# Summing the cells of layer 1: three slots in place of two, and the third bf16 part made ahead of the next one-hot

## What was changed

`sum_pass` gets three slots (`DEEP`) where it had two: the waits that guard a slot reach three units back. The one-hots move from the scratch area to `msg_all`, which this stage did not use. VectorE's order in a round becomes `lo`, `mark`, `left` (before: `mark`, `left`, `lo`), and ScalarE's `mid` moves one round back. The row numbers that `mark` compares with are copied once to PSUM as float32 (`bank[6]`) and read from there. The loop's body grows from 14 units to 42, since slots and buffers are chosen by constants.

```diff
--- before.py
+++ after.py
@@ -64,7 +64,8 @@
 WHOLE = 1.5 * 2.0 ** 23
 CUT = 7
 UNITS = TILES * TILES // CUT
-PER = 2 * CUT
+DEEP = 3
+PER = 2 * DEEP * CUT
 LAST = N_EDGES // GE
 LAST_P = (N_EDGES - LAST * GE) // SUB
 assert TILES % CUT == 0 and (N_EDGES - LAST * GE) % SUB == 0 and GROUPS - LAST <= SLOTS
@@ -241,9 +242,9 @@
     cell_buf = [parts_all[:, b * TILES * ROW:(b + 1) * TILES * ROW] for b in range(2)]
     msum = acc[:, NPAD - TILES * D:]
     HOTW, SPW = CUT * P // 2, CUT * 3 * D // 2
-    hot_n = [scratch[:, b * HOTW:(b + 1) * HOTW].bitcast(BF16) for b in range(2)]
-    three = [scratch[:, 2 * HOTW + b * SPW:2 * HOTW + (b + 1) * SPW].bitcast(BF16) for b in range(2)]
-    rem = [scratch[:, 2 * HOTW + 2 * SPW + b * CUT * D:2 * HOTW + 2 * SPW + (b + 1) * CUT * D] for b in range(2)]
+    hot_n = [msg_all[:, s * HOTW:(s + 1) * HOTW].bitcast(BF16) for s in range(DEEP)]
+    three = [scratch[:, s * SPW:(s + 1) * SPW].bitcast(BF16) for s in range(DEEP)]
+    rem = [scratch[:, DEEP * SPW + s * CUT * D:DEEP * SPW + (s + 1) * CUT * D] for s in range(DEEP)]
 
     w_pq = [sb(f"w_pq{l}", [D + 1, 2 * HID]) for l in (0, 2, 3)]
     w_pq = {0: w_pq[0], 2: w_pq[1], 3: w_pq[2]}
@@ -1621,13 +1622,16 @@
     def sum_pass():
 
         cell_in = [Tally(sem(f"m_cell_in{b}")) for b in range(2)]
-        hot_ready, hi_ready, rem_ready, mid_ready, three_ready, seg_done, out_done = (
+        hot_ready, hi_ready, rem_ready, mid_ready, three_ready, seg_done, out_done, iota_out = (
             Tally(sem(f"m_{n}")) for n in ("hot_ready", "hi_ready", "rem_ready", "mid_ready", "three_ready",
-                                           "seg_done", "out_done"))
+                                           "seg_done", "out_done", "iota_out"))
 
         def unit(k, i):
 
-            return i * PER + k, i * 2 + k // CUT, k % CUT, k // CUT % 2, k % 2
+            return i * PER + k, i * 2 * DEEP + k // CUT, k % CUT, k // CUT % 2, k % DEEP
+
+        def cells_in(eng, k, i):
+            cell_in[k // CUT % 2].wait(eng, 16 * (i * DEEP + k // CUT // 2 + 1))
 
         def m_of(b, u):
             return cell_buf[b][:, u * CUT * ROW:(u + 1) * CUT * ROW].rearrange("p (t w) -> p t w", w=ROW)[:, :, 0:D]
@@ -1656,18 +1660,18 @@
             def _(dve):
                 def mark(k, i):
                     n, c, u, b, s = unit(k, i)
-                    cell_in[b].wait(dve, 16 * (i + 1))
-                    seg_done.wait(dve, n - 1)
+                    cells_in(dve, k, i)
+                    seg_done.wait(dve, n - DEEP + 1)
                     of = cell_buf[b].bitcast(BF16)[:, u * CUT * 2 * ROW:(u + 1) * CUT * 2 * ROW]\
                         .rearrange("p (t w) -> p t w", w=2 * ROW)[:, :, 2 * D:2 * D + 1]
                     nc.vector.tensor_tensor(hot_n[s].rearrange("p (t n) -> p t n", n=P), of.to_broadcast((P, CUT, P)),
-                                            iota_n[:, None, :].to_broadcast((P, CUT, P)), ALU.is_equal)\
+                                            bank[6][:, None, 0:P].to_broadcast((P, CUT, P)), ALU.is_equal)\
                         .then_inc(hot_ready.sem, 1)
 
                 def left(k, i):
                     n, c, u, b, s = unit(k, i)
                     hi_ready.wait(dve, n + 1)
-                    three_ready.wait(dve, n - 1)
+                    three_ready.wait(dve, n - DEEP + 1)
                     nc.vector.tensor_tensor(rem3(s), m_of(b, u), part(s, 0), ALU.subtract).then_inc(rem_ready.sem, 1)
 
                 def lo(k, i):
@@ -1683,15 +1687,17 @@
                                                 bank[b][:, 0:3 * D].rearrange("p (k d) -> p d k", k=3), AX.X, ALU.add)\
                             .then_inc(out_done.sem, 1)
 
-                over(dve, [(0, mark), (0, left), (1, lo), (3, result)], PER, UNITS, 1)
+                nc.vector.tensor_copy(bank[6][:, 0:P], iota_n[:, :]).then_inc(iota_out.sem, 1)
+                iota_out.wait(dve, 1)
+                over(dve, [(1, lo), (0, mark), (0, left), (3, result)], PER, UNITS, 1)
                 out_done.wait(dve, TILES)
 
             @block.scalar
             def _(act):
                 def hi(k, i):
                     n, c, u, b, s = unit(k, i)
-                    cell_in[b].wait(act, 16 * (i + 1))
-                    seg_done.wait(act, n - 1)
+                    cells_in(act, k, i)
+                    seg_done.wait(act, n - DEEP + 1)
                     nc.scalar.activation(part(s, 0), m_of(b, u), ACT.Copy).then_inc(hi_ready.sem, 1)
 
                 def mid(k, i):
@@ -1699,7 +1705,7 @@
                     rem_ready.wait(act, n + 1)
                     nc.scalar.activation(part(s, 1), rem3(s), ACT.Copy).then_inc(mid_ready.sem, 1)
 
-                over(act, [(0, hi), (0, mid)], PER, UNITS, 1)
+                over(act, [(0, hi), (1, mid)], PER, UNITS, 1)
 
             @block.gpsimd
             def _(pool):
```

## The program it belongs to

```python
def _L1_gnn_ref(x, edge_index, edge_attr, W1, b1, ln_g, ln_b, W2, b2, eps):
    row, col = (edge_index[0], edge_index[1])      # row = src, col = dst (sorted)
    message = jax.nn.relu(x[col] + edge_attr)      # (200000, 64)
    message_reduce = jax.ops.segment_sum(message, row, num_segments=x.shape[0])
    h = (1.0 + eps) * x + jax.nn.relu(message_reduce)
    ...

h = jnp.maximum(_layernorm(x, axis=-1), 0.0)
x = x + _L1_gnn_ref(h, edge_index, edge_attr_64, ...)
```

## The kernel as it stood

| | |
|---|---|
| median of 3 runs | 9932.27 us (9926.38 to 9932.74) |
| the profiled execution | 9927.25 us |
| its span in the profile | 9925.5 us |
| busy in the whole span: PE, DVE, ACT, POOL | 6311.6, 4947.0, 2322.8, 5991.6 us |
| `sum_pass`: first one-hot starts, last one-hot starts | 4197.4, 5458.7 us |
| 4190 to 5470 us: PE, DVE, ACT, POOL busy | 439.1, 755.7, 396.6, 1.1 us |
| granted TensorE clock there | 0.50 (1.2 GHz) |
| DMA there: share of the engines, GB/s | 0.17, 63 |
| load of one result tile's cells (1592.5 KB) | 6.6 us from issue to landing |

### One profiled run, no edit

One profiled execution on the slowest core, in us unless ns is written; L12 is line 12 of the kernel. 1 busy time (PEld: TensorE's weight loads), 2 busy tenths in 40 slices (PEclk: granted clock), 3 DMA queues, 4 the chain that ended last, 5 costly groups with the idle time before them and its releaser, 6 DMA issues. The chain is left out here.

```text
span 9925.5 us, 163910 instructions
## 1 busy us (share of the span) xinstructions
PE 6311.6 (64%) x33017; PEld 5418.7 (55%) x33017; DVE 4947.0 (50%) x12841; ACT 2322.8 (23%) x5687; POOL 5991.6 (60%) x6299
## 2 busy tenths in 40 slices
PE   5888888875555555433333655555557777777773
PEld 4777777764444444322222555555555566666661
DVE  4333333345555555555555322222222677777775
ACT  1111111114333333333333200000001233333330
POOL 3777777747777777600000377777774677777770
PEclk9999999985555555555555555555555555555555
DMA  3444444432222222211111111111111223222220
GB/s 101 125 122 122 124 122 124 123 80 68 67 67 67 67 67 67 65 66 63 62 66 53 30 41 41 41 41 41 41 41 37 82 83 83 82 83 83 82 83 10
DMA packets 725154, 722.53 MB, mean 73 GB/s; under 512 B 396209, under 2 KB 542662, under 8 KB 718798
## 3 DMA queue, kind: packets, MB, share of 16 engines
q1 hardware_dynamic: 473648, 329.43, 11.9%
q0 software_dynamic: 200608, 310.11, 11.5%
q10 hardware_dynamic: 50830, 82.24, 2.7%
HBM read 569.81 MB, written 151.97 MB: 73 GB/s over the span
## 5 line engine op out<-in xcount | busy, mean ns | idle before, releaser
L1077 POOL DMA_INDIRECT work<-p_tab,idx x4704 | 4459.4, 948 | 1749.2 <-issue 1429.1
L1113 PE MATMUL bank<-rows,stack_all 64*128 64x128 f32 (+1 forms) x9408 | 2391.5, 432 | 1545.3 <-DVE stack_all L1247 1542.5
L1113 PEld LDWEIGHTS bank<-rows,stack_all 64*128 64x128 f32 (+1 forms) x9408 | 2090.0, 324 | 1763.8 <-DVE stack_all L1247 1041.9
L1266 DVE TENSOR_TENSOR work<-work,bank 128x512 f32<-128x512 f32 (+1 forms) x1176 | 703.7, 598 | 2550.2 <-DMA work<-p_tab,idx 2549.9
L1511 POOL DMA_INDIRECT cells<-msg_all,idx_e x1564 | 1497.3, 957 | 550.7 <-issue 474.8
L1127 PE MATMUL bank<-onehot,msg_all 128*128 128x32 f32 (+2 forms) x9408 | 1592.3, 333 | 20.3 <-DVE onehot L1330 8.9
L1127 PEld LDWEIGHTS bank<-onehot,msg_all 128*128 128x128 f32 (+2 forms) x9408 | 1434.6, 258 | 241.7 <-issue 186.1
L1526 PE MATMUL bank<-rows,stack_all 32*128 32x64 f32 x3136 | 767.2, 422 | 902.0 <-ACT stack_all L1549 900.2
L1178 ACT ACTIVATE msg_all<-work 128x512 f32<-128x512 f32 (+1 forms) x784 | 410.6, 524 | 3566.7 <-DVE work L1266 3549.2
L1526 PEld LDWEIGHTS bank<-rows,stack_all 32*128 32x128 f32 x3136 | 696.2, 323 | 983.4 <-ACT stack_all L1549 732.8
L1717 PE MATMUL bank<-work 128*128 128x192 bf16 x2401 | 438.6, 358 | 859.9 <-DVE work L1676 803.0
(11 more groups left out here) (192 smaller groups left out, 6386.1 us busy)
## 6 DMA issues: line engine op xcount, KB each, us to landing
stack_all<-dst_f SPq DMA_DIRECT2D x1568, 64.0 KB
cells<-zero_row ACTq DMA_DIRECT2D x98, 796.2 KB
parts<-cells SPq DMA_DIRECT2D x49, 1592.5 KB, 6.6
work<-p_tab,idx POOLq DMA_INDIRECT x4704
stack_all<-in_feat_cols SPq DMA_DIRECT2D x784, 64.0 KB
work<-in_edge SPq DMA_DIRECT2D x392, 128.0 KB
cells<-msg_all,idx_e POOLq DMA_INDIRECT x1564
idx<-in_src_tiles SPq DMA_DIRECT2D x1176, 2.0 KB
```

The source lines that it names most:

```text
L1077: pool.indirect_dma_start(z[q][:, j * hid:(j + 1) * hid], None, p_tab[layer], bass.IndirectOffsetOnAxis(ap=idx[q][:, j:j + 1], axis=0))\
L1113: mm = nc.tensor.matmul(bank[q % 2][:, j * hid:(j + 1) * hid], stack[q][0:depth, j * P:(j + 1) * P], rows[q][0:depth, 0:hid], start=True, ...
L1266: nc.vector.tensor_tensor(z[q][:, 0:SUB * hid], z[q][:, 0:SUB * hid], bank[q % 2][:, 0:SUB * hid], ALU.add).then_inc(c["z_ready"].sem, 1)
```

## Forecast, written ahead of the run

It took the VectorE-TensorE alternation in the cell-summing stage, 3.69 us a unit, as the bound. A new 2.84 us cycle saves 0.85 us a unit, times 343 is 290 us, giving 9642 us, range 9600 to 9690.

## On the chip

Change in run time: -3.1%.

| | before | after |
|---|---|---|
| median | 9932.51 us (4 runs) | 9619.27 us (4 runs, 9617.13 to 9619.91) |
| ratio | | 0.9685, interval 0.9669 to 0.9702 |
| profiled execution, its span | 9927.25, 9925.5 us | 9619.66, 9617.9 us |
| first one-hot of the stage to the last (start to start) | 4197.4 to 5458.7: 1261.3 us | 4197.0 to 5154.6: 957.6 us |
| that by 342 steps | 3.69 us | 2.80 us |

The kernel became 313.2 us faster. The two profiles differ by 307.6 us in span, and 303.7 us of that lie between the first and the last one-hot of the changed stage.

What follows compares the result with a forecast made beforehand.

Steps and rivals of the forecast that it cites:

- strict alternation of VectorE and TensorE: Cell-summing stage, 343 units: each engine waits for the other, 3.69 us a unit; VectorE idles 509.4 us for TensorE.
- must wait for ScalarE's middle part: Cell-summing stage: a unit's third part directly follows its remainder, so ScalarE's 0.58 us between them joins the path.
- The sum: New cycle per unit: third part 0.54, one-hot 1.01, remainder 0.62, hand-over 0.03, middle part 0.58, hand-over about 0.06: 2.84 us.
- the hand-over from ScalarE back to VectorE: End of the middle part to the third part: about 0.06 us, estimated between the 0.03 and 0.14 seen.
- The reduction: Cell-summing stage: the result's reduction falls into the new gap on VectorE; no size given.
- The operand in PSUM: One-hot with one operand from PSUM: slope about 1.05 ns per element, fixed part near 150 ns, so no change.
- The loads: Cell-summing stage: loads land in 6.6 us, are issued every seven units, now 20 us apart, and stay hidden.
- The stall at each pass of the loop: Loop body of 42 units: over 36 us at each of eight passes means slower; 40 us gives 9962 us; chance 0.02.
- the attribution: Cell-summing stage: three slots take TensorE, its hand-overs and the 509.4 us off the path; the new order adds another wait.

## Afterwards

### Why the prediction was right, with one term too long and one cause left undivided

The forecast was 9642 us, and 9619.27 us was measured. The main cause of the gain is that VectorE's one-hot no longer waits for TensorE to finish a unit: 509.4 us of that idle time in the kernel before, none after. In its place came 207.2 us in which VectorE waits for ScalarE's middle part. A unit went from 3.69 to 2.80 us.

- **What bounds the stage.** The prediction read a strict alternation of VectorE and TensorE, 3.69 us a unit, and took the 509.4 us in which VectorE waits for TensorE as what could be gained. That held: of the 307.6 us by which the profiled span shrank, 303.7 us lie between the first and the last one-hot of this stage.
- **What replaces it.** It foresaw that the third part of a unit, now directly behind that unit's remainder, must wait for ScalarE's middle part. That held: the third part has 0.64 us of idle time before it.
- **The sum.** It put a unit at 2.84 us: third part 0.54, one-hot 1.01, remainder with its hand-over 0.65, middle part with the hand-over back 0.64. The starts in the changed kernel's trace are 0.55, 0.99, 0.66 and 0.60 us apart, 2.80 in all. The term that was mis-sized is the hand-over from ScalarE back to VectorE, estimated at 0.06 us and measured at 0.02 (the middle part starts at 4834.25 and lasts 0.58, the third part starts at 4834.85), and beside it the one-hot by 0.02; the other two are 0.01 longer each. 0.04 us times 342 is 14 of the 23 us that the forecast was too high. Most of the rest is outside the stage: the profile of before, from whose rows the sum was made, is 5 us shorter than its median, and 3 to 4 us of the difference of the two spans lie behind the stage. No run explains either of these two.
- **The reduction** was expected to fall into the new gap, and it does: where it stands, the third part's idle time is 0.37 us in place of 0.64, and the cycle keeps its length (4829.80 to 4832.60 us between two one-hots).
- **The operand in PSUM** (the one-hot's row numbers) was expected to change nothing. With the row numbers read from SBUF the stage took 959.1 us against 957.6 from the first one-hot to the last.
- **The loads** stayed hidden: the one-hot waits 6.7 us for a transfer, once, at the start of the stage. Nor did the longer loop body show: with 28 units in the body (two slots, VectorE's new order, ScalarE's old) the stage took 957.6 us, as it does with 42. The stall at each pass of the loop that would have made the kernel slower did not come.
- **The step that failed is the attribution.** The prediction said that TensorE leaves the path because of the third slot, and put down VectorE's new order as a cost alone. With two slots and VectorE's new order (ScalarE's order as before) the kernel gained 309.8 us, as much as with the whole change (313.2 us). With three slots and both old orders it gained 540.5 us, with VectorE busy for all of a 600 us stretch. So either of the two takes TensorE out of the cycle. On top of the third slot the two new orders together cost 0.70 us a unit (2.80 against 2.10); the wait for ScalarE comes with VectorE's order, since it is the same 207.2 us with two slots and ScalarE's old order. With two slots and both new orders the gain was 161.6 us, since ScalarE's first part then waits for TensorE and holds the middle part behind it; that is what the third slot is for in the changed kernel. The number 9642 did not depend on this step, as it was summed for the whole change.

The Trainium skill ("Perfetto Trace Analysis", Optimization Strategy) says that a gap which keeps repeating on the engine that should be saturated can mean that buffers ran out. In the kernel before that fits in part: the 1.53 us before nearly each one-hot went away with a third slot and the old orders, but they also went away with two slots and VectorE's new order. In the changed kernel it does not fit: the 0.64 us before each third part are the same with three slots as with two slots and ScalarE's old order, and with three slots they went away when the two orders were put back.

### What to carry to other kernels

Before a slot is added to break an alternation of two engines, write down for each engine the order of its steps over two rounds, and ask of every step which engine made its input, and how much other work stands between: a step that directly follows the one that starts its input on another engine pays for that engine's whole step and both hand-overs (0.64 us here, 0.58 of it ScalarE's middle part). With other work in between the wait can vanish: in the kernel with three slots and the old orders a third part, a one-hot and a remainder of other units stand between a unit's remainder and its third part, and VectorE does not wait. How little would be enough was not run. When two changes come together, sum each of them alone too: here the third slot with the old orders was worth 540.5 us, VectorE's new order with two slots 309.8 us, and the whole change 313.2 us.

### What the runs showed of the hardware

A recorded duration can grow while the engine keeps its pace. In the kernel with three slots and the old orders, where VectorE never idles, the one-hot's record lasts 1.08 us at the start of the stage and 1.42 us at its end, and the remainder's grows from 0.62 to 0.95, while a unit without a reduction stays at 2.07 us from start to start. Here are two one-hots and the remainder behind each, early and late in the stage of that kernel, and between them two pairs of a remainder and the middle part that waits for it:

```profile
4203.41 1.08 DVE L1667 TENSOR_TENSOR msg_all<-parts,bank 128x896 bf16<-128x896 bf16 x1
4204.41 0.62 DVE L1675 TENSOR_TENSOR work<-parts,work 128x448 f32<-128x448 f32 x1
...
4223.28 0.63 DVE L1675 TENSOR_TENSOR work<-parts,work 128x448 f32<-128x448 f32 x1
...
4223.94 0.58 ACT L1706 ACTIVATE work<-work 128x448 bf16<-128x448 f32 x1 [1.02 <-DVE work L1675]
...
4840.22 0.94 DVE L1675 TENSOR_TENSOR work<-parts,work 128x448 f32<-128x448 f32 x1
...
4841.20 0.58 ACT L1706 ACTIVATE work<-work 128x448 bf16<-128x448 f32 x1 [1.02 <-DVE work L1675]
...
4912.94 1.42 DVE L1667 TENSOR_TENSOR msg_all<-parts,bank 128x896 bf16<-128x896 bf16 x1
...
4913.94 0.96 DVE L1675 TENSOR_TENSOR work<-parts,work 128x448 f32<-128x448 f32 x1
```

The next instruction starts 1.00 us behind the one-hot in both cases, so for what VectorE itself can do, starts and not durations are to be added up. Whoever waits for the result does see the late end: the middle part starts 0.66 us behind the start of its remainder early on and 0.98 us in mid-stage, each time 0.03 to 0.04 us behind the recorded end. The runs don't show why the records grow.

An operand in PSUM did not make the one-hot dearer. The Trainium skill ("Perfetto Trace Analysis", Optimizing Scalar/DVE Operations) puts VectorE's overhead at about 60 ns an operation on SBUF and about 125 ns on PSUM; here, with one of the two operands in PSUM, the one-hot took 1082 ns against 1085 with both in SBUF, and the remainder behind it started 1.00 us after it in both, so the difference does not show for this form.
